# Two output rows at a time for the last image's experts, a new order on VectorE, and a later wait for the residual on TensorE

## The chip, the core and the metric

The kernel runs on one core of a Trainium2 chip. Five engines work side by side and meet only at semaphores: TensorE (PE in the rows, its weight loads PEld) multiplies matrices into PSUM, VectorE (DVE) and ScalarE (ACT) work on PSUM and SBUF, GpSimd (POOL) on SBUF, and SyncE (SP) issues DMAs. The metric is device time in microseconds (us), the median over runs.

## The reference

Four images of 64 channels and 56x56 pixels pass through four layers. What matters of them:

```python
def L0(x, weights):            # binary 3x3 convolution, partial sums of 16 taps rounded and clipped
    psum = einsum('blnt,ntc->blnc', patches(x), sign(weights))
    acc = round(clip(psum / 16, -16, 15)).sum(axis=2)
    return wrap_to_8_bits(acc) * 16 * scale
def L1(x, ...):                # attention over the 3136 pixels of an image
    q, k, v = ...              # 8, 8 and 64 channels
    return gamma * (softmax(q.T @ k) @ v) + x
def L2(x, ...):                # depthwise 3x3, BN, relu, cut; pointwise, BN, relu, cut
    y = cut(relu(bn1(depthwise(x) + dw_b)), 4.0)
    return cut(relu(bn2(pw_w @ y + pw_b)), 0.001)
def L3(x, ...):                # eight experts, two of them for each image
    probs = softmax(mean(x, axis=(2, 3)) @ router_w.T + router_b)
    top, at = top_k(probs, 2); weights = top / top.sum()
    out = silu(bn(shared_w @ x)) + x
    for e in at:
        h = silu(bn1(conv3x3(x, w1[e])))       # 64 -> 128 channels
        out += weights[e] * bn2(w2[e] @ h)     # 128 -> 64 channels
    return out
```

All of it is float32; the kernel keeps L0's exact integers in bfloat16.

## The kernel before, in words

An image lies on 128 partitions as two halves of 28 rows with 64 channels each. The program runs in stages. Round -1 sets up constants and does L0 of image 0. Then for b = 0 to 3 an attention stage of image b is followed by a round b, and a last stage does the experts of image 3. A round b holds three streams that one list of 72 blocks interleaves on every engine: L0 and the q, k and v products of image b+1 (`main_step`, `sum_step`, `qk_step`, `values`), L2 and the router of image b (`tap`, `pointwise`, `weigh_expert`), and the experts of image b-1 (`conv`, `w2`, `total`). `PLANS`, `MAINS`, `SUMS`, `QK_AT` and `V_AT` say in which block each step stands; each engine runs its own rows strictly in the order in which they are written.

L0's products, q, k and v go through a ring of two pairs of PSUM banks (`ring_banks`). TensorE may write a pair again only when the engine that empties it is through (`ring_free`): ScalarE's rounding (L673) for a main step, VectorE's `qk_left` (L1287) for q or k, VectorE's `values` (L1302) for v. A q or k is cut into three bfloat16 parts: ScalarE's `first_part` (L680), VectorE's `qk_left` (L1287), ScalarE's `second_part` (L688), VectorE's `last_third` (L1293). Within a block VectorE runs first the clips (L1238), then L2's steps (taps L1332), then `qk_left`, `last_third` of the q or k of two blocks earlier, `values` (L1302) and, every 18 blocks, `total` (L1426, L1430).

The attention's sums stand in the four banks of `acc`; `residual` (L1316, L1319) reads them, adds x1 and counts `x2_done`. In the rounds TensorE waits for `x2_done` ahead of block 0. L0 products go to `work`, not to `acc`.

In the last stage the experts run alone. A pair of steps (two expert halves) is nine blocks of a 3x3 convolution and one of `w2`. A block is two float32 matmuls of 392 columns, one for each half of 128 outputs; four records stand for it in the trace. Tap pairs use all 128 rows of the array because a second copy of the image, shifted by a pixel or a row, lies on the upper partitions; the ninth tap (L1012) runs on four 64x64 tiles. SP makes these copies (`copy_x3`, L535). ScalarE's `silu` (L733) empties each half, and `w2` (L1034) waits for both. Before the convolution stands the `shared_product` (L993), whose `shared_silu` (L725) waits until the stores of image 2 have left `shared`.

## Time and profile before

| | us |
|---|---|
| median of 3 runs | 1099.91 (1098.45 to 1100.39) |
| the profiled execution | 1099.43 |
| its span, first to last instruction | 1097.5 |

Of the span PE is busy 88%, ACT 74%, DVE 72% and POOL 14%. Every time below is from this one execution; 1.93 us of it lie outside the span. In the rows L is the line of the kernel, `xN` the instructions that a row merges, and the bracket the idle time of the engine just before, with what ended it.

### The profile page before, as it was taken

The numbers are of one execution on the slowest core, as the hardware profiler recorded it, in microseconds if no ns is written. First come the engines' busy times: TensorE is split into PE (matmuls) and PEld (weight loads), VectorE is DVE, ScalarE is ACT, GpSimd is POOL, SyncE is SP. The second block draws the span as 40 slices with busy tenths as digits, with TensorE's granted clock in tenths as the row PEclk, the third lists the DMA queues.
The fourth block names the chain that finished last, engine by engine and source line by source line (L and its number), as shares of the span: only waits on it lengthen the run. The fifth ranks groups of instructions, "written<-read, shape, count | busy, mean of one in ns | idle before, by whom it ended". The sixth has DMA issues, their size and how long they took to land.

```text
span 1097.5 us, 20461 instructions
## 1 busy us (share of the span) xinstructions
PE 963.5 (88%) x7128; PEld 402.9 (37%) x7128; DVE 787.0 (72%) x2006; ACT 816.5 (74%) x1971; POOL 151.0 (14%) x290
## 2 busy tenths in 40 slices
PE   0679699998777899998889899988889899999998
PEld 0336333333333233344443233344444333343333
DVE  7457699996866999968554999958554899965200
ACT  0477799997776899977775899976775899943311
POOL 0000045220000352210000352200000122210000
PEclk9979989998796899999999899999999899999999
DMA  7994006903435069022430668023420600002400
GB/s 240 288 317 125 20 1 239 289 1 87 132 107 124 1 210 305 14 69 77 122 77 9 129 230 268 1 54 86 128 76 9 130 1 1 2 2 56 96 15 15
DMA packets 97828, 113.98 MB, mean 104 GB/s; under 512 B 8430, under 2 KB 93950, under 8 KB 97726
## 3 DMA queue, kind: packets, MB, share of 16 engines
q1 hardware_dynamic: 95264, 109.79, 35.6%
q10 hardware_dynamic: 2462, 2.89, 0.8%
q8 instruction: 56, 0.92, 0.4%
q14 instruction: 46, 0.38, 0.1%
HBM read 51.12 MB, written 48.11 MB: 90 GB/s over the span
## 4 chain that ended last, share of the span: by engine, by line
ACT 37%; PE 34%; issue 15%; DVE 10%; DMA 1%; SPq 1%; POOL 0%; DVEq 0%; ACTq 0%; POOLq 0%
ACT probs L696 26%; PE acc L1018 12%; PE work L848 6%; ACT rounded L673 5%; PE acc L917 3%; DVE probs L1287 3%; PE acc L862 2%; ACT probs L680 2%; PE acc L1012 2%; PE acc L1034 2%; PE work L876 2%; ACT factor L701 2%; PE work L906 2%; DVE rounded L1238 1%; DVE dw_y L1332 1%
## 5 line engine op out<-in xcount | busy, mean ns | idle before, releaser
L696 ACT ACTIVATE probs<-work,neg_max 128x448 f32<-128x448 f32 (+1 forms) x700 | 434.6, 648 | 13.2 <-DVE neg_max L1254 13.2
L1254 DVE TENSOR_REDUCE neg_max<-work 128x1 f32<-128x448 f32 (+1 forms) x700 | 393.5, 616 | 8.2 <-PE work L906 8.2
L917 PE MATMUL acc<-probs,rounded 128*64 128x448 f32 (+3 forms) x1600 | 336.3, 502 | 2.3 <-POOL rounded L628 2.2
L673 ACT ACTIVATE rounded<-work 128x784 int16<-128x784 f32 x288 | 226.4, 819 | 95.3 <-PE work L848 89.3
L906 PE MATMUL work<-k,q 96*64 96x448 bf16 x1372 | 248.5, 381 | 21.2 <-ACT probs L696 9.7
L628 POOL TENSOR_TENSOR rounded<-v_bias,v_factor 128x256 f32<-128x256 f32 (+1 forms) x200 | 108.1, 561 | 816.5 <-DVE v_factor L1271 816.5
L848 PE MATMUL work<-front,w_lhs 96*64 96x392 bf16 x1152 | 161.6, 370 | 61.4 <-DVE probs L1287 22.5
L1238 DVE TENSOR_SCALAR rounded<-rounded 128x784 bf16<-128x784 int16 x288 | 101.8, 360 | 127.7 <-ACT rounded L673 126.7
L906 PEld LDWEIGHTS work<-k,q 96*64 96x64 bf16 x1372 | 78.5, 109 | 284.3 <-ACT probs L696 272.7
L696 ACT ACTIVATION_READ_ACCUMULATOR probs<-work,neg_max 128x1 f32 (+1 forms) x700 | 154.3, 220 | 0.0
L1018 PE MATMUL acc<-x_hv,chosen 128*64 128x392 f32 x768 | 153.0, 497 | 0.7 <-DVE x_pad L1319 0.6
L917 PEld LDWEIGHTS acc<-probs,rounded 128*64 128x64 f32 (+1 forms) x1600 | 117.2, 139 | 33.2 <-issue 8.3
L848 PEld LDWEIGHTS work<-front,w_lhs 96*64 96x64 bf16 x1152 | 63.7, 118 | 139.3 <-issue 48.0
L733 ACT ACTIVATE probs<-acc,chosen 128x392 f32<-128x392 f32 x64 | 43.2, 675 | 85.8 <-PE acc L1018 85.7
L862 PE MATMUL acc<-rounded,sel 128*64 128x392 bf16 x576 | 95.1, 367 | 4.8 <-DVE probs L1245 3.3
L1018 PEld LDWEIGHTS acc<-x_hv,chosen 128*64 128x64 f32 x768 | 55.8, 137 | 39.8 <-issue 31.4
L1332 DVE SCALAR_TENSOR_TENSOR dw_y<-x_pad,dw_w,dw_y 128x784 f32<-128x784 f32 x64 | 64.6, 1028 | 0.0
L1426 DVE SCALAR_TENSOR_TENSOR shared<-acc,b_gated,shared 128x392 f32<-128x392 f32 x16 | 9.8, 614 | 73.6 <-PE acc L1034 73.6
L862 PEld LDWEIGHTS acc<-rounded,sel 128*64 128x64 bf16 x576 | 36.4, 119 | 53.8 <-issue 26.8
L1287 DVE SCALAR_TENSOR_TENSOR probs<-work,qk_bias,probs 96x784 f32<-96x784 f32 x30 | 30.7, 1029 | 31.1 <-ACT probs L680 31.0
L680 ACT ACTIVATE probs<-work,qk_bias_m,part_mask 96x784 bf16<-96x784 f32 x30 | 29.8, 999 | 23.2 <-PE work L876 23.2
L1018 PE MATMUL acc<-front,chosen 128*64 128x392 f32 x256 | 45.3, 496 | 0.0
(193 smaller groups left out, 639.7 us busy)
## 6 DMA issues: line engine op xcount, KB each, us to landing
im2col<-parts SPq DMA_DIRECT2D x72, 609.0 KB, 7.7
front<-im2col SPq DMA_DIRECT2D x288, 152.2 KB, 2.8
x_hv<-x SPq DMA_DIRECT2D x24, 406.0 KB, 8.4
front<-x SPq DMA_DIRECT2D x8, 406.0 KB, 8.5
out<-shared SPq DMA_DIRECT2D x32, 98.0 KB, 2.2
xf<-in_x SPq DMA_DIRECT2D x6, 406.0 KB, 10.2
x_hv<-in_L_conv_w ACTq DMA_DIRECT2D x1, 2304.0 KB, 14.5
k<-in_L_conv_w ACTq DMA_DIRECT2D x1, 256.0 KB
```

The costliest lines, as they stand in the source:

```text
L628: pool.tensor_tensor(v_scaled[0:rows, odd, lo:hi], vt, f, ALU.mult).then_inc(v_ready, 1)
L673: act.activation(rounded[:, m % RING], ring_banks(b, "main", m), ACT.Copy).then_inc(round_done, 1)
L696: act.activation(probs[0:rows, odd, u], work[0:rows, energy_bank(t % TURN, u), 0:KEYS], ACT.Exp, bias=neg_max[0:rows, odd, u:u + 1], accum ...
L848: mm = pe.matmul(out[C * half:C * half + C, h], w0_lhs[:, g, half, :], img[:, h, :, 0:W], start=True, stop=True)
L862: mm = pe.matmul(acc[C * h:C * h + C, l0_bank(b, s), 0:CH], sel[:], clipped[:, j % RING, h], start=(g == 0), stop=(g == NPAIR - 1))
L906: mm = pe.matmul(work[r:r + C, energy_bank(t % TURN, u), 0:KEYS], queries[:, t * P + r:t * P + r + C], rhs, start=True, stop=True)
L917: mm = pe.matmul(acc[C * h:C * h + C, s, 0:n], v_scaled[0:rows, odd, u, :], probs[0:rows, odd, u, at:at + n], start=(t == 0), stop=(t == N ...
L1018: mm = pe.matmul(acc[C * part:C * part + C, CONV_BANK + half, 0:CH], chosen[:, e % 2, ex, to:to + C], taps(src, slice(0, P), at, c + NSUB ...
L1238: dve.tensor_scalar(clipped[:, m % RING], rounded[:, m % RING], QMIN, QMAX, ALU.max, ALU.min)\
L1254: dve.tensor_reduce(neg_max[0:rows, t % 2, u:u + 1], work[0:rows, energy_bank(t % TURN, u), 0:KEYS], AX.X, ALU.max, negate=True).then_inc( ...
L1287: dve.scalar_tensor_tensor(out=rest[:, i % 2], in0=ring_banks(b, "qk", i)[0:QROWS], scalar=qk_bias[:, w:w + 1], in1=h1[:, i % 2], op0=ALU. ...
L1332: dve.scalar_tensor_tensor(out=dw_y[:, r0:r0 + n], in0=src, scalar=w, in1=dw_y[:, r0:r0 + n], op0=ALU.mult, op1=ALU.add).then_inc(tap_done, 1)
```

## The change

It does three things.

**Last image's experts.** A unit is four or three pairs of output rows in each half of the image (`UNIT_PAIRS`), for one expert: 8 units in place of 8 pairs of steps. Four combinations of the input rows (planes: row 0 minus row 2, row 1 plus row 2, row 2 minus row 1, row 3 minus row 1 of a group of four) are convolved along the row only, each with its own combination of the expert's taps, and the two output rows come from sums and differences: planes 1 and 2 are copied out of PSUM (`copy_sum`), added and subtracted (`mix`), and planes 0 and 3 added to these (`row_of_pair`). A unit is six blocks of convolution and one of `w2`. GpSimd makes the planes from x3, SP copies them into `front` (16 DMAs in place of 8 of twice the size) and swaps one tap of the weights between the halves, VectorE combines the weights (`plane_weights`). The shared product reads x3 itself, on two 64x64 tiles at a time in place of four.

**VectorE's order.** `qk_left` stands ahead of L2's steps of its block, `last_third` three blocks after its q or k in place of two, and in rounds 1 and 2 the weighing of the experts in blocks 62 to 64 in place of 48 to 50.

**TensorE's wait.** `x2_done` is waited for behind block 0's main steps in place of ahead of them.

`dw_y` now has the pitch of 58, since a plane is staged in it.

```diff
+PLANES = ((0, 2), (1, 2), (2, 1), (3, 1))
+PLANE_ORDER = (1, 2, 0, 3)
+UNIT_PAIRS, UNIT_AT = (4, 3, 4, 3), (0, 4, 7, 11)
+UNIT_ORDER = ((1,), (1, 2), (2,), (0,), (0, 3), (3,))
...
-    Plan(tuple(1 + 6 * k // 5 for k in range(2 * KK)), 23, 24, 27, (29, 31), 40, 42, 44, 46, 48),
+    Plan(tuple(1 + 6 * k // 5 for k in range(2 * KK)), 23, 24, 27, (29, 31), 40, 42, 44, 46, 62),
...
+        def plane_bank(p):
+            return work[:, 1 + p] if p in (1, 2) else acc[:, CONV_BANK + p // 3]
...
+            def copy_plane(k):
+                sp.wait_ge(planes_made, k + 1)
+                for copy in range(2):
+                    for h in range(2):
+                        to = PLANE * PLANE_ORDER[k] + 1 - copy + HPAIRS * PITCH * h
+                        sp.dma_start(planes[C * copy:C * copy + C, to:to + HPAIRS * PITCH],
+                                     staged[k][C * h:C * h + C].rearrange("p y x -> p (y x)")).then_inc(planes_in[k // 2], 16)
+            def swap_taps():
+                sp.wait_ge(chosen_done, B * TOPK)
+                for h in range(2):
+                    sp.dma_start(swapped[C * h:C * h + C, :, 0, :],
+                                 chosen[C - C * h:P - C * h, (B - 1) % 2, :, 3 * HID:4 * HID]).then_inc(swap_in, 16)
...
-                    copy_x3(b)
+                    halo_x3(b)
+                    for k in range(4):
+                        copy_plane(k)
+                    swap_taps()
...
+            pool.wait_ge(x3_halo_in, 32)
+            for k, p in enumerate(PLANE_ORDER):
+                one, other = (x3_pad[:, (B - 1) % 2, y:y + HROWS - 1:2, 1:1 + W] for y in PLANES[p])
+                pool.tensor_tensor(staged[k][:, :, 1:1 + W], one, other, ALU.add if p == 1 else ALU.subtract).then_inc(planes_made, 1)
...
+            def copy_sum(k, i):
+                n = 2 * UNIT_PAIRS[k // TOPK] * W
+                act.wait_ge(unit_mm, NCOPY * k + i + 1)
+                if k > 0 and i == 0:
+                    act.wait_ge(mix_done, k)
+                act.activation(copied[:, i, 0:n], plane_bank(1 + i)[:, 0:n], ACT.Copy).then_inc(copy_done, 1)
+            def unit_silu(k):
+                ex, n, e = k % TOPK, 4 * UNIT_PAIRS[k // TOPK] * W, B - 1
+                act.wait_ge(pair_done, 2 * k + 2)
+                act.activation(pair_rows[:, k % 2, 0:n], pair_rows[:, k % 2, 0:n], ACT.Silu, ...
...
+            for m in range(UNIT_BLOCKS):
+                k, n = divmod(m, BPU)
+                if n == 1 and k > 0:
+                    unit_silu(k - 1)
+                if n in (2, 3):
+                    copy_sum(k, n - 2)
+                if m == 4:
+                    shared_silu(B, B - 1, 1)
...
-                if b >= 0:
-                    pe.wait_ge(x2_done, b + 1)
                 for m in range(BLOCKS):
                     if ahead:
                         for j in SUMS[b][m]:
                             sum_step(b, j)
                         for j in MAINS[b][m]:
                             main_step(b, j)
+                    if b >= 0 and m == 0:
+                        pe.wait_ge(x2_done, b + 1)
...
+            def unit_block(m):
+                k, i = divmod(m, BPU)
+                ex, r0, n = unit_of(k)
+                cols = 2 * n * W
...
+                if i < 2 and k > 0:
+                    pe.wait_ge(copy_done, 2 * k - 1 + i)
+                if i in (3, 4) and k > 0:
+                    pe.wait_ge(pair_done, 2 * k + i - 4)
...
+            last_shared(0)
+            for m in range(UNIT_BLOCKS):
+                unit_block(m)
+                if m == 4:
+                    last_shared(1)
+                if m % BPU == 3 and m > BPU:
+                    unit_w2(m // BPU - 1)
+            unit_w2(NUNITS - 1)
...
+            def mix(k):
+                dve.wait_ge(copy_done, 2 * k + 2)
...
+                dve.tensor_tensor(got[:, 0:n], copied[:, 0, 0:n], copied[:, 1, 0:n], ALU.add)
+                dve.tensor_tensor(got[:, n:2 * n], copied[:, 0, 0:n], copied[:, 1, 0:n], ALU.subtract).then_inc(mix_done, 1)
+            def row_of_pair(k, i):
+                dve.wait_ge(unit_mm, NCOPY * k + 3 + i)
...
+                dve.tensor_tensor(got, plane_bank(3 * i)[:, 0:n], got, ALU.add).then_inc(pair_done, 1)
...
                     for j in MAINS[b][m] if ahead else ():
                         clip(b, j)
+                    for i in QK_AT[b][m] if ahead else ():
+                        qk_left(b, i)
...
+                        if b == B - 1 and m == plan.weigh + 4:
+                            plane_weights()
-                    for i in QK_AT[b][m] if ahead else ():
-                        qk_left(b, i)
-                    for i in QK_AT[b][m - 2] if ahead and m > 1 else ():
+                    for i in QK_AT[b][m - 3] if ahead and m > 2 else ():
                         if i < LAST_K:
                             last_third(b, i)
...
+            for m in range(UNIT_BLOCKS):
+                k, n = divmod(m, BPU)
+                if n == 0 and k > 0:
+                    row_of_pair(k - 1, 1)
+                if n == 4:
+                    mix(k)
+                if n == 5:
+                    row_of_pair(k, 0)
+                if k > 1 and k % 2 == 0 and n == 4:
+                    unit_total(k // 2 - 1)
```

On TensorE in the last stage, before, after the first pair: one pair of steps (L1018 and L1012 the convolution, L1034 `w2`).

```order
L1018 MATMUL acc<-front,chosen 64x392 [waits silu_done]
L1018 MATMUL acc<-front,chosen 64x392
L1012 MATMUL acc<-front,chosen 64x392 x4
L1018 MATMUL acc<-front,chosen 64x392 x8
L1018 MATMUL acc<-front,chosen 64x392 [waits silu_done]
L1018 MATMUL acc<-front,chosen 64x392 x5
L1034 MATMUL acc<-probs,chosen 64x392 [waits silu_done]
L1034 MATMUL acc<-probs,chosen 64x392
```

The same place now, unit 1 (L1216 and L1210 the six blocks, L1229 `w2` of unit 0; `rounded` holds the combined weights).

```order
L1216 MATMUL work<-front,rounded 64x448 [waits copy_done]
L1216 MATMUL work<-front,rounded 64x448
L1210 MATMUL work<-front,rounded 64x448 [waits copy_done]
L1210 MATMUL work<-front,rounded 64x448 x3
L1216 MATMUL work<-front,rounded 64x448 x2
L1216 MATMUL acc<-front,rounded 64x448 [waits pair_done]
L1216 MATMUL acc<-front,rounded 64x448
L1229 MATMUL acc<-probs,chosen 64x448 [waits sum_done,silu_done]
L1229 MATMUL acc<-probs,chosen 64x448
L1210 MATMUL acc<-front,rounded 64x448 [waits pair_done]
L1210 MATMUL acc<-front,rounded 64x448 x3
L1216 MATMUL acc<-front,rounded 64x448 x2
```

Ten blocks have become seven, the blocks on four tiles (rows with four matmuls) two in place of one, and the waits for ScalarE alone have become waits for ScalarE's copies and VectorE's rows.

On VectorE in round 1, before, around the first `values` (L1302; L1332 a tap, L1287 `qk_left`, L1293 `last_third`).

```order
L1332 SCALAR_TENSOR_TENSOR dw_y<-x2_pad,dw_w,dw_y 128x784 [waits tap_done]
L1293 TENSOR_TENSOR q9<-probs 96x2x392 [waits qk_h2]
L1302 SCALAR_TENSOR_TENSOR v_bias<-work,gamma,bv_gamma 128x192 [waits v_mm]
L1302 SCALAR_TENSOR_TENSOR v_bias<-work,gamma,bv_gamma 128x128
L1426 SCALAR_TENSOR_TENSOR shared<-acc,b2_gated,shared 128x392 [waits sh_done,gated_done,w2_mm]
```

The same place now (L1488 a tap, L1449 `last_third`, L1458 `values`, L1643 and L1647 the two halves of `total`).

```order
L1488 SCALAR_TENSOR_TENSOR dw_y<-x2_pad,dw_w,dw_y 128x14x56 [waits tap_done]
L1458 SCALAR_TENSOR_TENSOR v_bias<-work,gamma,bv_gamma 128x192 [waits v_mm]
L1458 SCALAR_TENSOR_TENSOR v_bias<-work,gamma,bv_gamma 128x128
L1643 SCALAR_TENSOR_TENSOR shared<-acc,b2_gated,shared 128x392 [waits sh_done,gated_done,w2_mm]
L1647 SCALAR_TENSOR_TENSOR shared<-x3,stat,shared 128x392 [waits sum_done]
L1394 TENSOR_SCALAR rounded<-rounded 128x784 [waits round_done]
L1449 TENSOR_TENSOR q9<-probs 96x2x392 [waits qk_h2]
```

`values` no longer stands behind the last third of q; that has moved behind `total` and a clip.

On TensorE at the start of round 0, before, behind the attention's last product (L848 a main step).

```order
L848 MATMUL work<-front,w0_lhs 64x392 [waits round_done,x2_done]
L848 MATMUL work<-front,w0_lhs 64x392 x3
L848 MATMUL work<-front,w0_lhs 64x392 [waits round_done,tile_in0]
L848 MATMUL work<-front,w0_lhs 64x392 x3
L848 MATMUL work<-front,w0_lhs 64x392 [waits round_done]
```

The same place now (L945 a main step).

```order
L945 MATMUL work<-front,w0_lhs 64x392 [waits round_done]
L945 MATMUL work<-front,w0_lhs 64x392 x3
L945 MATMUL work<-front,w0_lhs 64x392 [waits round_done,tile_in0]
L945 MATMUL work<-front,w0_lhs 64x392 x3
L945 MATMUL work<-front,w0_lhs 64x392 [waits round_done,x2_done]
```

The wait for the residual has moved from main step 2 to main step 4. In rounds 1 and 2 it has moved behind two main steps that wait for `sh_done`.

## Rows read from the trace of the kernel before

**Rows 1.** Stages: engine busy times, then TensorE's clock, DMA share, GB/s

```profile
core 0: us, PE busy (x) PEld busy (x) DVE busy (x) ACT busy (x) POOL busy (x), PEclk, DMA share, GB/s
330.00:359.60 29.60, 21.55 (x176) 9.90 (x172) 19.44 (x53) 17.03 (x23) 0.00 (x0) 0.65 0.51 107
478.50:605.00 126.50, 111.01 (x989) 53.62 (x980) 78.28 (x170) 88.30 (x116) 0.00 (x0) 1.00 0.29 77
1035.00:1097.50 62.50, 57.26 (x370) 21.86 (x368) 6.26 (x10) 12.66 (x18) 0.00 (x0) 0.97 0.07 17
```

**Rows 2.** Timeline of TensorE in the last stage: start us, us, instruction

```profile
1080.81 0.89 PE L1012 MATMUL acc<-front,chosen 64*64 64x392 f32 x8
1081.63 4.83 PE L1018 MATMUL acc<-front,chosen 128*64 128x392 f32 x28
1086.29 0.83 PE L1034 MATMUL acc<-probs,chosen 128*64 128x392 f32 x4
1086.95 0.83 PE L1018 MATMUL acc<-front,chosen 128*64 128x392 f32 x4
1087.70 0.89 PE L1012 MATMUL acc<-front,chosen 64*64 64x392 f32 x8
```

**Rows 3.** Timeline at the start and the end of the last stage

```profile
1035.18 1.55 PE L993 MATMUL work<-front,sh_cut 64*64 64x392 f32 x16
1039.36 1.90 ACT L725 ACTIVATE shared<-work,vecs,bn_scale 128x784 f32<-128x784 f32 x2 [5.05 <-DMA out<-shared]
...
1092.16 0.88 PE L1034 MATMUL acc<-probs,chosen 128*64 128x392 f32 x4 [0.78 <-ACT probs L733]
1093.75 0.63 DVE L1430 SCALAR_TENSOR_TENSOR shared<-x,stat,shared 128x392 f32<-128x392 f32 x1
```

**Rows 4.** Groups of one shape: busy us, mean ns, idle before

```profile
L696 ACT ACTIVATE probs<-work,neg_max 128x448 f32<-128x448 f32 x672 | 417.4, 649 | 13.2 <-DVE neg_max L1254 13.2
L673 ACT ACTIVATE rounded<-work 128x784 int16<-128x784 f32 x288 | 226.4, 819 | 95.3 <-PE work L848 89.3 <-PE acc L862 4.9
L733 ACT ACTIVATE probs<-acc,chosen 128x392 f32<-128x392 f32 x64 | 43.2, 675 | 85.8 <-PE acc L1018 85.7
L725 ACT ACTIVATE shared<-work,vecs,bn_scale 128x784 f32<-128x784 f32 x8 | 7.6, 1000 | 6.5 <-DMA out<-shared 5.0 <-PE work L993 1.4
L1293 DVE TENSOR_TENSOR q<-probs 96x784 bf16<-96x784 f32 x16 | 15.4, 965 | 0.0
L1319 DVE TENSOR_TENSOR x_pad<-acc,x_pad 128x224 f32<-128x224 f32 x4 | 1.5, 383 | 0.0
L1426 DVE SCALAR_TENSOR_TENSOR shared<-acc,b_gated,shared 128x392 f32<-128x392 f32 x16 | 9.8, 614 | 73.6 <-PE acc L1034 73.6
```

**Rows 5.** What makes and moves planes: GpSimd's groups, then timeline, then DMA window

```profile
L645 POOL TENSOR_TENSOR xf<-xf,parts 128x504 f32<-128x504 f32 x6 | 6.6, 1107 | 0.5
L645 POOL TENSOR_TENSOR xf<-xf,parts 128x336 f32<-128x336 f32 x6 | 4.8, 802 | 0.0
...
1009.25 10.63 SPq L535 DMA_DIRECT2D front<-x  x8
1024.78 0.16 DVE L1408 COPY chosen<-table 128x3 f32 x1
...
1009.00:1027.00 18.00, 17.94 (x114) 7.07 (x112) 6.69 (x27) 6.72 (x12) 0.00 (x0) 1.00 0.96 207
```

**Rows 6.** Timeline of round 1: a v, a q and another v

```profile
516.26 0.96 DVE L1293 TENSOR_TENSOR q<-probs 96x784 bf16<-96x784 f32 x1
517.96 0.52 PE L848 MATMUL work<-front,w_lhs 96*64 96x392 bf16 x4 [1.05 <-DVE v_bias L1302]
521.20 1.03 DVE L1287 SCALAR_TENSOR_TENSOR probs<-work,qk_bias,probs 96x784 f32<-96x784 f32 x1 [1.46 <-ACT probs L680]
522.28 0.52 PE L848 MATMUL work<-front,w_lhs 96*64 96x392 bf16 x4 [1.70 <-DVE probs L1287]
548.58 0.86 PE L848 MATMUL work<-front,w_lhs 96*64 96x392 bf16 x8 [0.34 <-DVE v_bias L1302]
```

**Rows 7.** Timeline of round 0: its start, and the first q

```profile
258.74 1.52 PE L848 MATMUL work<-front,w_lhs 96*64 96x392 bf16 x8 [1.96 <-DVE x_pad L1319]
282.30 1.03 DVE L1332 SCALAR_TENSOR_TENSOR dw_y<-x_pad,dw_w,dw_y 128x784 f32<-128x784 f32 x1
284.32 0.53 PE L848 MATMUL work<-front,w_lhs 96*64 96x392 bf16 x4 [2.12 <-DVE probs L1287]
```

**Rows 8.** Timeline of TensorE in round -1: two waits for v

```profile
72.48 1.52 PE L848 MATMUL work<-front,w_lhs 96*64 96x392 bf16 x8 [1.03 <-DVE v_bias L1302]
...
120.62 0.86 PE L848 MATMUL work<-front,w_lhs 96*64 96x392 bf16 x8 [1.17 <-DVE v_bias L1302]
```

More of the change, by code:

```diff
@@ L272, in build @@
         h1, h2 = halves[:, 0:2], halves[:, 2:4]
+        pool_flat = probs[:].rearrange("p a u n -> p (a u n)")
+        pair_rows = pool_flat[:, 4 * CH:4 * CH + 4 * UNIT].rearrange("p (a n) -> p a n", a=2)
+        copied = pool_flat[:, 4 * CH + 4 * UNIT:4 * CH + 6 * UNIT].rearrange("p (a n) -> p a n", a=2)
         neg_max = sb("neg_max", [P, 2, NE])
@@ L411, in ring_free @@
                 return
-            at = RINGS[b].index((kind, i)) - 2
+            at = RINGS[b].index((kind, i)) - (2 if b < B else 1)
             if at < 0:
@@ L779, in _ @@
                 image_round(b)
-            for i in range(2):
-                shared_silu(B, B - 1, i)
-            for i in range(NCONV):
-                silu(B - 1, i)
+            shared_silu(B, B - 1, 0)
+            for m in range(UNIT_BLOCKS):
[6 more added lines that the diff above has]
+                    shared_silu(B, B - 1, 1)
+            unit_silu(NUNITS - 1)
         @block.tensor
@@ L1078, in _, with last_shared @@
                 image_round(b)
-            e = B - 1
-            shared_product(B, e, 0)
-            shared_product(B, e, 1)
-            for m in range(BLOCKS):
-                conv(e, m)
-                if m % BPP == 2 and m > BPP:
-                    w2(B, e, m // BPP - 1)
-            w2(B, e, NPAIRS - 1)
+            def last_shared(i):
+                e = B - 1
+                if i == 0:
+                    pe.wait_ge(pooled_done, e + 1)
+                ring_free(B, "shared", i)
+                out = ring_banks(B, "shared", i)
+                for k in range(2):
+                    for h in range(2):
+                        rows, n = slice(C * h, C * h + C), (k + h) % 2
+                        at = ROWS * (2 * i + n)
+                        mm = pe.matmul(out[rows, n], sh_cut[rows], x3[rows, e % 2, at:at + ROWS, 1:1 + W], start=True, stop=True)
+                mm.then_inc(sh_mm, 1)
@@ new lines, in unit_w2 @@
+            def unit_w2(k):
+                e, (ex, _, n) = B - 1, unit_of(k)
+                pe.wait_ge(silu_done, e * NCONV + k + 1)
+                if ex == 0:
+                    pe.wait_ge(sum_done, e * NSUB + k // TOPK)
+                for h in range(2):
+                    src = pair_rows[:, k % 2, 0:4 * n * W].rearrange("p (j h r x) -> p h r j x", j=2, h=2, x=W)[:, h]
+                    mm = pe.matmul(acc[C * h:C * h + C, W2_BANK, 0:2 * n * W], chosen[:, e % 2, ex, AT_W2:AT_W2 + C], src,
+                                   start=(ex == 0), stop=(ex == 1))
+                mm.then_inc(w2_mm, 1)
@@ new lines, in unit_total @@
+            def unit_total(c):
+                e, at, n = B - 1, UNIT_AT[c], UNIT_PAIRS[c]
+                dve.wait_ge(w2_mm, e * NPAIRS + TOPK * (c + 1))
+                if c == 0:
+                    dve.wait_ge(gated_done, e + 1)
+                if c % 2 == 0:
+                    dve.wait_ge(sh_done, e * 2 + c // 2 + 1)
+                res = shared[:].rearrange("p s n -> p (s n)")[:, 2 * at * W:2 * (at + n) * W]
+                dve.scalar_tensor_tensor(out=res, in0=acc[:, W2_BANK, 0:2 * n * W], scalar=b2_gated[:, e % 2, 1:2],
+                                         in1=res, op0=ALU.add, op1=ALU.add).then_inc(sum_done, 1)
+                dve.wait_ge(sum_done, e * NSUB + c + 1)
+                rows = res.rearrange("p (r x) -> p r x", x=W)
+                dve.scalar_tensor_tensor(out=rows, in0=x3[:, e % 2, 2 * at:2 * (at + n), 1:1 + W], scalar=stat[:, e % 2, 3:4],
+                                         in1=rows, op0=ALU.mult, op1=ALU.add).then_inc(final_done, 1)
@@ L1488, in image_round @@
                     total(e, NSUB - 1)
[L1490 removed]
+            dve.wait_ge(zeros_built, 12)
             image_round(-1)
@@ L1497, in _ @@
                 image_round(b)
-            for c in range(NSUB):
-                total(B - 1, c)
+            for m in range(UNIT_BLOCKS):
[8 more added lines that the diff above has]
+                    unit_total(k // 2 - 1)
+            row_of_pair(NUNITS - 1, 1)
+            unit_total(NU - 1)
 def kernel(**inputs):
```

133 lines of the change are left out of this document (108 added, 25 removed).

## The prediction

> **What bounds the kernel now.** I read the stages first, for what each engine does in them: in round 1 TensorE is busy for 111.01 of 126.5 us, and in the last stage for 57.26 of 62.5 us, at a granted clock of 1.00 and 0.97, while VectorE and ScalarE work 6.26 and 12.66 us of the last stage [rows 1]. So the last stage is TensorE's from its first product to the last `w2`, and what shortens TensorE's own work there shortens the span. Then the timeline of TensorE, for one pair of the last stage [rows 2], and the two ends of that stage [rows 3]; the groups by shape, for what ScalarE and VectorE will need for their new operations [rows 4]; GpSimd, SP and the DMA share around 1009 to 1027, for the planes [rows 5]; and the timelines of the rounds for the idle time of TensorE that a reordering could take away [rows 6 to 8].
>
> **The experts on TensorE.** From one four-tile block to the next a pair takes 1087.70 - 1080.81 = 6.89 us; an ordinary block of 392 columns takes 1086.95 - 1086.29 = 0.66 [rows 2]. Around the four-tile block there is more: the block ahead of it takes 1087.70 - 1086.95 = 0.75 and it itself 1081.63 - 1080.81 = 0.82, so that one change of tiles and back costs 0.09 + 0.16 = 0.25 [rows 2]. A unit has seven blocks of 448 or 336 columns, 392 on average, and makes this change twice, as the new order on TensorE shows: 7 x 0.66 + 2 x 0.25 = 5.12 us. Scaled by columns, a unit of 448 is 7 x 0.754 + 0.5 = 5.78 and one of 336 is 4.46. Eight units in place of eight pairs: 8 x (6.89 - 5.12) = 14.2 us less.
>
> The Trainium skill (TensorEngine Tiling (Array Packing), Key Properties) says that a change of the tiling mode drains TensorE, which speaks against this change, since it doubles the changes per unit; the 0.25 us agrees that something is lost, and without that loss the sum would be 4 us better.
>
> Three things are added. The shared product runs 16 records in 1.55 us on four tiles [rows 3], so each half of it (8 records) has four 64x64 matmuls at a time; on two tiles at a time I take twice that, 1.5 us more, with none at one end (if the second half falls into waits) and 4.6 more, three times 1.55, at the other (if the two tiles run one after the other). The end is longer: after the last block come the last `row_of_pair`, a silu over 672 elements and a smaller `w2` and `total`; the pass and the longer silu less the shorter rest make +0.45. And ScalarE and VectorE now work in the loop.
>
> **The loop of ScalarE and VectorE.** Per unit they form a chain: silu, two copies, two `mix`, two `row_of_pair`, and again silu. No row shows the copies or the mix, so I bound them by neighbours [rows 4]. Silu: the step from 392 to 784 elements costs 1000 - 675 = 325 ns, 0.829 ns an element, hence 1.09 us for 896. A copy of 448: 819 - 336 x 0.829 = 0.54 at the low end (L673), 0.649 at the high end (the exponential of 448). A `row_of_pair` adds PSUM to SBUF as L1319 does: 383 ns at 224, and from there to L1293's 965 at 784 is 1.04 ns a column, hence 0.62 at 448; the high end is L1426, 614 at 392, or 0.67. A mix half: 965 - 336 x 1.04 = 0.62. From the start of L1430 less the 0.614 of the operation ahead of it, VectorE starts 0.1 us after `w2` ends (1092.16 + 0.88 = 1093.04) [rows 3, 4]; two such handoffs make 0.2. Together 1.09 + 1.08 + 1.24 + 1.24 + 0.2 = 4.85 for 448, and by the same slopes 4.0 for 336. Every second unit has a `total` on VectorE, 0.67 or 0.56 a unit: 5.5 and 4.6 a unit against TensorE's 5.78 and 4.46. So TensorE sets the pace in the big units and the loop barely in the small ones: 4 x 5.78 + 4 x 4.6 = 41.5, 0.4 more than TensorE's 41.0; I add 0.3 for the first unit's fill. The low bound is no wait at all. At the high end, with long copies and rows and four handoffs of 0.2, a unit takes 6.43 and 5.68, together 48.4, 7 us more.
>
> **Planes and weights in time.** SP's copies start at 1009.25, when x3 is done [rows 5]; now the halo's rows go first (I take 3 us, to 1012.1), then GpSimd makes four planes of 784 elements: from 802 ns at 336 and 1107 at 504 a slope of 1.815 ns, so 1.61 us each, until 1018.6. The bytes stay 16 x 208 KB = 3.33 MB, at 207 GB/s [rows 5] 16 us from about 1014 to 1030. The swap stands on SP behind the planes, and its weights are ready after L1408 of 1024.78, so it lands at about 1031; after it `plane_weights` has seven small operations, 2.7 us at the 383 ns of the nearest small row [rows 4]: ready at 1033.7. TensorE needs them at 1035.18 + 1.5 = 1036.7 [rows 3]. Three microseconds of cover, so this costs nothing; without the cover every later microsecond is one of the end. The first part of `plane_weights` stands on VectorE among L2's last steps, outside TensorE's path. In the last stage the `shared_silu`, which waits for the stores until 1039.36 [rows 3], is off TensorE's path, as before.
>
> The sum for the experts: -14.2 + 1.5 + 0.45 + 0.4 + 0.3 = -11.55, rounded to -11.5.
>
> **VectorE's order.** In round 1 a `last_third` of 0.96 us at 516.26 runs ahead of `values`, and TensorE's main step then waits 1.05 for `v_bias`; the new order puts `values` ahead of it. Two later v's cost 0.34 each, one at 548.58 and one at 577.49 like it [rows 6]. At most 0.96 + 0.34 + 0.34 = 1.64, twice for rounds 1 and 2: 3.3. The moved `qk_left` gains nothing there: the wait of 1.70 at 522.28 ends with an L1287 that itself waited 1.46 for ScalarE [rows 6]. In round 0 a tap of 1.03 at 282.30 stands ahead of it, and TensorE waits 2.12 [rows 7]: up to 1.0. In round -1 `values` costs waits of 1.03 and 1.17 [rows 8]; up to 0.96 of each, 1.9. Moving the weighing takes VectorE's small operations out of the middle of a round and puts them near its end, where I see 2 to 3 us of room before the next attention; I cost it at nothing, and at +1 us a round if the room is not there, since the last v then stands behind it and TensorE's attention behind that.
>
> **TensorE's wait.** In round 0 the first two main steps, 1.52 us, wait 1.96 for `residual` (L1319) [rows 7]. They now run ahead of that wait: up to 1.5. Queued behind the moved wait is all of the block's convolution work and L2's, which needs x2 anyway. In rounds 1 and 2 the two main steps wait for `sh_done`, later than x2, so nothing changes; no row lets it lose there more than the main steps' own length.
>
> The potential is 3.3 + 1.0 + 1.9 + 1.5 = 7.7 us. All of it passes if nothing else is late; none of it, or a loss of 2, if ScalarE, which empties the ring for the main steps, holds up the next one instead. ScalarE's roundings (L673) waited 89.3 us for TensorE's main steps over the whole run [rows 4], so mostly it is ScalarE that has time. The full value is therefore the nearer end, but some of what is won will be waited out at the next step of the ring; I take two thirds, -5.1.
>
> **Sum.** 1099.43 (1097.5 of span and 1.93 around it, 0.5 below the median) - 11.5 - 5.1 = 1082.8 us.
>
> **Rivals.**
> - The loop sets the pace of the units. For: 4.6 against 4.46 in the small units, operations with no row of their own. Against: TensorE's 5.78 in the big ones. Price: half-way to the high bound, (0.7 + 7)/2 = 3.9 in place of 0.7, thus 1086.0.
> - The planes come late. For: pieces half as long, a DMA share of 0.96 already [rows 5]. At half the speed the 16 us become 32, the weights are ready at 1049.7, 13 us late: 1095.8. Against: the bytes are the same, and a run of 3.2 KB a partition is still a long one. It starts to count when the copies take over 19 us.
> - The new order gives nothing, since the ring waits for ScalarE in turn: 1087.9. For: ScalarE ended the wait of 1.70 at 522.28 by way of L1287. Against: in the rows where `v_bias` ended the wait VectorE came last.
> - Slower than before: the units' waits lower TensorE's clock. In round 0, from 330 to 359.6, TensorE was busy 21.55 of 29.6 us and its granted clock was 0.65, against 1.00 in round 1 with 111.01 of 126.5 [rows 1]. If the eight units ran at 0.65, their 41.0 us would be 63.1: 1082.8 + 22.1 = 1104.9. It decides from a mean clock of 41.0/(41.0 + 16.6) = 0.71 downwards. Against: 0.97 in the present last stage, and a busy share that should stay above 90%.
>
> The Trainium skill (Perfetto Trace Analysis, Matmul Optimizations) says that the matmul engine scales its power with its utilization and matmuls should therefore run back to back; the rows of round 0 agree, and by that rule the last of these rivals would come true if the loop opened gaps between the blocks.
>
> **Chances.** The forecast 0.58, the loop 0.16, the order for nothing 0.11, the planes 0.09, the clock 0.06. About 0.2% (2.2 us) is what a measurement of this kernel can tell from no change. Only the clock case is slower; planes at half speed would still leave 3.6 us, planes slower still would come out at no change. So faster 0.91, same 0.04, slower 0.05. The range: downwards all of the order's 7.7 and no added waits, and the shared product for half its price, 1099.43 - 14.2 + 0.75 + 0.45 - 7.7 = 1078.7, and 2 us more for a smaller cost of switching; upwards the loop and the order's case together reach 1087.9 + 3.2 = 1091.1, and I add 1 for the planes: 1077 to 1092.
>
> **What would show it.** In the profile after: a period of 5.8 us for big and 4.5 for small units on TensorE, with waits for `copied` and `pair_rows` below 0.3 us a unit; a last stage of about 51 us at a clock of 0.95 or more; the first unit starting within 1 us of the end of the first shared product, without a wait for planes or weights; no wait for `v_bias` above 0.3 at the main steps of rounds -1, 1 and 2; the first main step of round 0 directly behind the attention. It would be wrong if the units' period is above 6 us with waits for ScalarE or VectorE, if the first unit waits for a DMA, or if a round is as long as before though its `v_bias` waits are gone.

## The result, and the profile after

The changed kernel takes 1072.12 us (median of 4, 1070.45 to 1073.46) against 1099.18 in the same comparison: a ratio of 0.9758 (95%: 0.9738 to 0.9778), 27 us less. The forecast was 1082.8 with a range of 1077 to 1092: 16.6 us less were forecast and 27 came, so the sign was right, the gain 10 us short and the time below the range. The profiled execution took 1071.84, with a span of 1070.0.

By stage, the kernel before; columns as in [rows 1]: rounds -1, 0, 1 and 2, and the last stage. A round runs from the end of the last product of the attention ahead of it (round -1 from the start of the span) to the first product of the next attention, the last stage from its shared product to the end of the span.

```profile
0.00:135.70 135.70, 83.63 (x794) 47.26 (x794) 80.58 (x236) 73.34 (x91) 2.46 (x30) 0.92 0.68 200
256.78:357.26 100.48, 76.81 (x615) 33.61 (x614) 69.89 (x157) 72.78 (x94) 0.00 (x0) 0.76 0.49 123
478.49:602.87 124.38, 110.09 (x982) 53.27 (x974) 76.41 (x166) 87.70 (x115) 0.00 (x0) 1.00 0.29 78
723.93:851.34 127.41, 111.79 (x983) 54.07 (x974) 76.43 (x166) 88.99 (x116) 0.00 (x0) 0.99 0.28 76
1035.18:1097.50 62.32, 57.08 (x370) 21.85 (x368) 6.26 (x10) 12.66 (x18) 0.00 (x0) 0.97 0.07 17
```

The same five of the changed kernel.

```profile
0.00:132.45 132.45, 78.64 (x794) 44.35 (x794) 81.17 (x238) 72.67 (x91) 2.63 (x32) 0.97 0.70 205
252.63:347.01 94.38, 68.38 (x615) 30.88 (x614) 69.57 (x157) 72.62 (x94) 0.00 (x0) 0.87 0.51 131
467.43:590.21 122.78, 109.72 (x983) 52.95 (x974) 76.40 (x166) 87.72 (x115) 0.00 (x0) 1.00 0.30 79
711.26:835.40 124.14, 109.74 (x983) 52.89 (x974) 76.41 (x166) 89.00 (x116) 0.00 (x0) 1.00 0.30 78
1018.34:1070.00 51.66, 45.36 (x306) 14.04 (x304) 22.76 (x42) 16.95 (x26) 0.00 (x0) 0.99 0.09 21
```

The last stage is 10.7 us shorter; round -1 3.3, round 0 6.1, round 1 1.6, round 2 3.3; the four attentions make 2.6 between them, round 3 nothing. Round 0 is the row to look at: the same 615 products, but 8.4 us less busy time, at a granted clock of 0.87 in place of 0.76, while idle time in the round (span less busy) went from 23.7 to 26.0 us. Round -1 is the same: 794 products, 5.0 us less busy. Over the whole page TensorE's busy time fell by 31.0 us (963.5 to 932.5), 11.7 of it in the last stage, and its idle time rose by 3.5. In the rounds idle time was won in 1 and 2 alone, 1.2 us in each.

Where the clock is low, before and after (same columns), in round 0 and the start of the attention behind it; first before:

```profile
257.00:268.00 11.00, 8.44 (x48) 3.41 (x50) 6.36 (x14) 6.07 (x8) 0.00 (x0) 0.54 0.48 131
284.00:300.00 16.00, 13.53 (x96) 5.59 (x97) 11.36 (x21) 10.84 (x14) 0.00 (x0) 0.57 0.33 89
336.00:371.00 35.00, 27.55 (x158) 10.99 (x156) 24.01 (x57) 22.14 (x48) 2.73 (x4) 0.56 0.26 53
```

After:

```profile
255.00:265.00 10.00, 8.83 (x62) 3.87 (x60) 6.60 (x17) 7.54 (x10) 0.00 (x0) 0.66 0.63 167
285.00:303.00 18.00, 13.84 (x116) 6.52 (x112) 14.11 (x27) 15.97 (x20) 0.00 (x0) 0.74 0.48 131
336.00:360.00 24.00, 16.25 (x106) 6.10 (x104) 18.53 (x41) 14.92 (x39) 2.73 (x4) 0.64 0.03 6
```

The same places are low, but less so. What the lower level (1.2 GHz) costs stands in single rows: the two main steps behind the residual's wait, eight records, took 1.52 us at 258.74 [rows 7], at a granted clock of 0.50, and such a pair takes 0.86 now, at 254.59, at 1.00. The second row is the first main step behind q:

```profile
254.59 0.86 PE L945 MATMUL work<-front,w_lhs 96*64 96x392 bf16 x8 [1.17 <-DVE x_pad L1475]
...
277.54 0.53 PE L945 MATMUL work<-front,w_lhs 96*64 96x392 bf16 x4 [1.39 <-DVE probs L1443]
```

Waits of TensorE by what ended them (total, times, longest), before and then after.

```profile
PE work L848 <- DVE probs L1287: 22.5, 19, 2.1
PE work L848 <- ACT rounded L673: 12.1, 32, 1.6
PE work L848 <- DVE v_bias L1302: 6.3, 10, 1.2
```

```profile
PE work L945 <- DVE probs L1443: 23.5, 19, 2.1
PE work L945 <- ACT rounded L749: 13.4, 32, 1.6
PE work L945 <- DVE v_bias L1458: 2.6, 5, 0.7
```

The waits for `v_bias` fell by 3.7 us; those for `qk_left` and ScalarE's rounding rose by 2.3. A faster TensorE that reaches the same ring earlier would do that; no run separates it.

The last stage, changed kernel, timeline of TensorE:

```profile
1018.34 1.53 PE L1187 MATMUL work<-x,sh_cut 64*64 64x392 f32 x8
1019.81 0.98 PE L1216 MATMUL work<-front,rounded 128*64 128x448 f32 x4
...
1024.68 1.54 PE L1187 MATMUL work<-x,sh_cut 64*64 64x392 f32 x8 [0.41 <-ACT shared L801]
1026.15 0.98 PE L1216 MATMUL acc<-front,rounded 128*64 128x448 f32 x4
...
1037.63 0.73 PE L1216 MATMUL work<-front,rounded 128*64 128x336 f32 x4
...
1042.21 0.92 PE L1216 MATMUL work<-front,rounded 128*64 128x448 f32 x4
...
1047.92 0.92 PE L1216 MATMUL work<-front,rounded 128*64 128x448 f32 x4
...
1053.82 0.73 PE L1216 MATMUL work<-front,rounded 128*64 128x336 f32 x4
...
1062.55 0.79 PE L1216 MATMUL acc<-front,rounded 128*64 128x336 f32 x4
1064.92 0.79 PE L1229 MATMUL acc<-probs,chosen 128*64 128x336 f32 x4 [1.59 <-ACT probs L824]
```

ScalarE, then VectorE, in a unit (their timelines; L819 a copy, L824 the silu, L1610 half a mix, L1618 a row):

```profile
1050.71 0.55 ACT L819 ACTIVATE probs<-work 128x448 f32<-128x448 f32 x1 [0.23 <-PE work L1216]
1054.70 1.14 ACT L824 ACTIVATE probs<-probs,chosen 128x896 f32<-128x896 f32 x1 [3.44 <-DVE probs L1618]
```

```profile
1051.83 0.62 DVE L1610 TENSOR_TENSOR probs<-probs 128x448 f32<-128x448 f32 x1
1053.15 0.62 DVE L1618 TENSOR_TENSOR probs<-acc,probs 128x448 f32<-128x448 f32 x1 [0.71 <-PE acc L1210]
```

A unit holds the `w2` of the unit ahead of it. Where that is of its own size, a unit of 448 columns takes 5.90 us (1047.92 to 1053.82) and one of 336 takes 4.58 (1037.63 to 1042.21). VectorE's row waits for TensorE (0.71), and no row of TensorE between 1026.15 and 1063.34 shows a wait: TensorE sets the pace, in the small units too.

### The profile page after: what moved, and what is told of

Its sections match the earlier page's. It is cut to its first block, busy times and chain, and to the rows that moved or that the text cites. A ratio compares the mean times of both kernels' runs of the same rounds, so it can differ in the third digit from the quotient of the medians.

```text
span 1070.0 us, 20415 instructions
## 1 busy us (share of the span) xinstructions
PE 932.5 (87%) x7064; PEld 387.3 (36%) x7064; DVE 810.1 (76%) x2049; ACT 819.8 (77%) x1979; POOL 157.9 (15%) x296
## 4 chain that ended last, share of the span: by engine, by line
ACT 37%; PE 35%; issue 14%; DVE 9%; DMA 3%; SPq 1%; POOL 0%; DVEq 0%; ACTq 0%; POOLq 0%
ACT probs L772 26%; PE acc L1114 9%; PE work L945 6%; ACT rounded L749 4%; PE acc L1014 3%; PE acc L959 3%; DVE probs L1443 3%; ACT probs L756 3%; PE work L973 2%; PE work L1003 2%; PE acc L1108 2%; ACT factor L777 2%; PE acc L1130 2%; DMA front<-im2col 1%; DVE dw_y L1488 1%
## 5 line engine op out<-in xcount | busy, mean ns | idle before, releaser
L772 ACT ACTIVATE probs<-work,neg_max 128x448 f32<-128x448 f32 (+1 forms) x700 | 434.6, 648 | 10.7 <-DVE neg_max L1410 10.7
L1003 PE MATMUL work<-k,q 96*64 96x448 bf16 x1372 | 247.1, 379 | 23.1 <-ACT probs L772 10.7
L945 PE MATMUL work<-front,w_lhs 96*64 96x392 bf16 x1152 | 152.9, 353 | 59.9 <-DVE probs L1443 23.5
L945 PEld LDWEIGHTS work<-front,w_lhs 96*64 96x64 bf16 x1152 | 60.7, 114 | 132.8 <-issue 40.0
L959 PE MATMUL acc<-rounded,sel 128*64 128x392 bf16 x576 | 90.3, 350 | 6.5 <-DVE probs L1401 3.3
L809 ACT ACTIVATE probs<-acc,chosen 128x392 f32<-128x392 f32 x48 | 32.4, 674 | 45.7 <-PE acc L1114 45.6
L1488 DVE SCALAR_TENSOR_TENSOR dw_y<-x_pad,dw_w,dw_y 128x784 f32<-128x784 f32 x64 | 64.6, 1028 | 0.0
L764 ACT ACTIVATE probs<-probs,part_mask 96x784 bf16<-96x784 f32 x32 | 30.3, 946 | 7.9 <-DVE probs L1443 7.9
L973 PE MATMUL work<-x_pad,wqk 64*64 64x392 f32 x240 | 27.5, 534 | 7.5 <-ACT rounded L749 3.6
```

The lines of the kernel that those rows point to most:

```text
L772: act.activation(probs[0:rows, odd, u], work[0:rows, energy_bank(t % TURN, u), 0:KEYS], ACT.Exp, bias=neg_max[0:rows, odd, u:u + 1], accum ...
L945: mm = pe.matmul(out[C * half:C * half + C, h], w0_lhs[:, g, half, :], img[:, h, :, 0:W], start=True, stop=True)
L959: mm = pe.matmul(acc[C * h:C * h + C, l0_bank(b, s), 0:CH], sel[:], clipped[:, j % RING, h], start=(g == 0), stop=(g == NPAIR - 1))
L1003: mm = pe.matmul(work[r:r + C, energy_bank(t % TURN, u), 0:KEYS], queries[:, t * P + r:t * P + r + C], rhs, start=True, stop=True)
L1488: dve.scalar_tensor_tensor(out=dw_y[:, r0:r0 + n], in0=src, scalar=w, in1=dw_y[:, r0:r0 + n], op0=ALU.mult, op1=ALU.add).then_inc(tap_done, 1)
```

## The experiments

**Theories.** Clock: the waits that were removed, or broken up, had lowered TensorE's granted clock in rounds -1 and 0; most of the unforeseen gain is clock. Waiting: the removed waits themselves are the gain, and they were priced too low. Ratios are to the kernel before, with the 95% interval; times are medians.

**One part each.** `a_only` is the changed kernel with these lines back as they were, so only the last stage is new; `order_and_wait` is the kernel before with them changed; `wait_only`, `third_only`, `qk_left_only` and `weigh_only` have one each of them.

```diff
-                if b >= 0:                                             # wait
-                    pe.wait_ge(x2_done, b + 1)
+                    if b >= 0 and m == 0:
+                        pe.wait_ge(x2_done, b + 1)
...
-                    for i in QK_AT[b][m - 2] if ahead and m > 1 else ():  # third
+                    for i in QK_AT[b][m - 3] if ahead and m > 2 else ():
...
+                    for i in QK_AT[b][m] if ahead else ():             # qk_left, now ahead of L2's steps
+                        qk_left(b, i)
...
-    Plan(..., 40, 42, 44, 46, 48),                                      # weigh
+    Plan(..., 40, 42, 44, 46, 62),
```

> The changed last stage alone; VectorE's order and TensorE's wait as in the kernel before. Both theories: the last stage 51.7 us in place of 62.3, so about 10.7 us less and 1088.5 us in all. Clock theory (the rest of the gain is TensorE's granted clock in rounds -1 and 0, given back by the removed waits): rounds -1 to 2 as long as before within 1 us, granted clock there 0.92 and about 0.75. Rival (the new layout of dw_y or the setup shifts the rounds): round -1 or 0 shorter by more than 2 us.

Measured 1087.69, 0.9907 (0.9875 to 0.9939), about 10 us less; its last stage took 51.09, round -1 135.07 at a clock of 0.92, round 0 102.89 at 0.77. That round is 2.4 us longer than in the kernel before, less than two executions of one kernel differ there (2.95, below): the planes and the new pitch gain nothing in the rounds.

> VectorE's order and TensorE's wait alone, the last stage as before. Both theories: 16.8 us less than before, 1082.4 us; if the parts don't act on one another. Clock theory: TensorE's busy time in rounds -1 and 0 falls by some 5 and 8 us at the same count of matmuls, its waits hardly. Rival (the waits themselves were the gain): busy time unchanged, waits less by 9 us.

Measured 1083.64, 0.9881 (0.9848 to 0.9914): 13 us less, where 16.8 were expected. With the last stage alone that makes 23 of the 27 us; the intervals together allow the gap. Rounds -1 and 0:

```profile
0.00:132.92 132.92, 78.80 (x794) 44.56 (x795) 81.01 (x236) 72.67 (x91) 2.46 (x30) 0.97 0.70 204
253.20:346.95 93.75, 67.84 (x614) 30.18 (x614) 69.26 (x157) 72.07 (x94) 0.00 (x0) 0.89 0.52 132
```

Busy time is down by 4.8 and 9.0 us, as the clock theory had it, and idle time up by 2.0 and 2.2, where the waiting theory had 9 us less.

> Only TensorE's wait for the residual moved. Waiting theory: at most 1.5 us less, all of it at the start of round 0; 1097.7 us. Clock theory: the start of round 0 gets the full clock sooner, another 1 to 3 us, so 1095 to 1097 us, with a granted clock of over 0.72 in the first 43 us of round 0.

Measured 1092.55, 0.9961 (0.9942 to 0.9980): 4 us (2.2 to 6.4 by the interval), more than the whole wait of 1.96 that it moves. Round 0 took 96.83 at 0.84.

> Only the last third of q and k one block later. Waiting theory: at most 3.3 us in rounds 1 and 2 and 1.9 in round -1, by the waits for v_bias: 1094 us or more. Clock theory: round -1 alone gives 3 us or more with a granted clock above 0.92, so 1092 us or less.

Measured 1087.02, 0.9911 (0.9881 to 0.9941), 10 us (6.5 to 13.1 by the interval): the largest part. Rounds -1, 0 and 1 of its profiled execution, with 1084.39 us the fastest of four:

```profile
0.00:131.18 131.18, 77.98 (x794) 44.05 (x795) 80.63 (x236) 72.67 (x91) 2.46 (x30) 0.97 0.70 207
251.20:349.00 97.80, 71.17 (x615) 31.21 (x615) 69.80 (x157) 72.27 (x94) 0.00 (x0) 0.84 0.50 126
469.33:591.77 122.44, 109.71 (x983) 52.98 (x975) 76.54 (x166) 87.68 (x115) 0.00 (x0) 1.00 0.30 79
```

In round 1, at full clock before and after, it gives 1.9 us, close to the 1.64 of waits counted ahead. In round -1, where waits of 2.2 stood, this execution gives 4.5 us, all of it busy time (5.65); the table further down shows that other executions give less.

> Only the first subtraction of q and k ahead of L2's steps. Waiting theory: up to 1.0 us less, in round 0. What the three runs so far leave over for it and the weighing (13.4 for all, 10.0 for the last third, 4.5 for the wait) is a loss of about 1 us: 1096 to 1099 us.

> Only the weighing of the experts in rounds 1 and 2 moved from block 48 to 62. Waiting theory: nothing, or 1 us a round more where the last v comes later, so 1097 to 1099 us. Clock theory: rounds 1 and 2 run at 1.00 and 0.99 already, so nothing either; a change in the attention behind them would speak for a third cause.

Measured 1099.22, 1.0008 (0.9989 to 1.0026), and 1098.94, 1.0005 (0.9987 to 1.0024): nothing, both. Taken out of the changed kernel, one at a time and together, they are worth nothing either:

> The changed kernel with the first subtraction of q and k behind L2's steps again. Alone that edit was worth nothing (0.2 us, within the interval). If the parts add up: 1072 us. If it helps only together with the others, by a better filled round 0: 1074 us or more, with a granted clock in round 0 below 0.87.

> The changed kernel with the weighing in block 48 again. Alone worth nothing. If the parts add up: 1072 us; rounds 1 and 2 as long as in the changed kernel (122.8 and 124.1) within 0.5 us.

> The changed kernel without both, so only the last stage, TensorE's wait and the last third. If the parts add up: 1072 us. From the sum of the single runs (last stage 9.4, wait 4.5, last third 10.0 less): 1075 us counted from 1099; below 1071 would mean that the other two cost something.

Measured 1073.29 (0.9771), 1074.13 (0.9759) and 1071.97 (0.9758), with intervals that hold the changed kernel's 0.9758. The gain is the last stage, the later last third and the later wait.

**Work without purpose in the idle time.** Matmuls whose result nobody reads fill TensorE's waits in round 0; no wait of another engine gets shorter by them. By the ring's order the condition holds for five main steps, thirty matmuls, and not for seven as the expectation says.

```diff
             def main_step(b, m):
...
+                at = RINGS[b].index(("main", m)) - 2
+                if b == 0 and at >= 0 and RINGS[b][at][0] == "qk":
+                    for _ in range(6):
+                        pe.matmul(acc[0:C, CONV_BANK + 1, 0:CH], w0_lhs[:, 0, 0, :], ...
```

> The kernel before, with six matmuls of 392 columns whose result nobody reads ahead of the seven main steps of round 0 that wait for a q or k: no wait of any other engine is shortened. Clock theory: they run in TensorE's idle time and keep the granted clock of round 0 above 0.76; round 0 gets 2 to 6 us shorter (1091 to 1095 us) although TensorE has more to do. Waiting theory: round 0 as long as before, or up to 3 us longer where six of them outlast the wait (1097 to 1100 us).

Measured 1095.74, 0.9964 (0.9948 to 0.9980), 3 to 4 us less. But its profiled execution doesn't bear out the reason (rounds 0 and 2):

```profile
256.42:356.49 100.07, 76.36 (x644) 34.53 (x644) 69.52 (x157) 72.30 (x94) 0.00 (x0) 0.85 0.49 123
722.92:848.64 125.72, 110.10 (x982) 53.16 (x974) 76.42 (x166) 88.93 (x116) 0.00 (x0) 1.00 0.29 77
```

Round 0 has a clock of 0.85 in place of 0.76 and is only 0.4 us shorter, for the fillers take time too. Of the 2.8 us by which the span is shorter, 1.7 lie in round 2, where there are no fillers: it ran at 1.00 in this execution and at 0.99 in the kernel before's. So this run doesn't show that fillers pay in the old order.

> The same matmuls in the changed kernel, whose round 0 runs at a clock of 0.87. Clock theory: round 0 2 to 4 us shorter than the changed kernel's 94.4, so 1068 to 1070 us. Waiting theory: 1072 us or more.

Measured 1067.84, 0.9726 (0.9689 to 0.9763); round 0 took 91.10 at 0.94, 3.3 us less with more work. With fillers at the ends of rounds -1 and 0 as well:

> The kernel with fillers in round 0, and more of them where rounds -1 and 0 end: 4 ahead of each of the last two sums, 6 ahead of the last k, and 6 (in another bank) behind the last v. Clock theory: the stretch of 0.64 at the end of round 0 and of 0.77 at the end of round -1 shortens, another 2 to 4 us, so 1064 to 1066 us. Waiting theory: no gain, 1068 us or more, as the fillers delay the last sums.

Measured 1067.48, 0.9731 (0.9707 to 0.9756), between what the two theories had. Neither stood beside the changed kernel, so the three were run side by side:

> The changed kernel itself, on one chip with the two kernels with fillers: 1072 us (0.976 of before).

> Fillers in round 0 at the waits for q and k, as before. Clock theory: 3 to 5 us less than the changed kernel beside it, by round 0 alone. Waiting theory: no less.

> With the fillers at the ends of rounds -1 and 0 too. If these help: at least 1 us less than the fillers in round 0 alone; the first pair of runs, 1067.5 and 1067.8 us, speaks for no difference.

Measured 1074.78, 0.9787 (0.9766 to 0.9809); 1071.22, 0.9750 (0.9726 to 0.9773); and 1067.90, 0.9724 (0.9709 to 0.9739). Fillers in round 0 alone are not told apart from none here: round 0 took 92.36 at 0.91, but round -1 of the same execution, where they don't act, took 135.82 at 0.90; with the ends filled too the kernel is 6.9 us faster than the changed kernel beside it, with intervals that don't meet. It beats both kernels. Its round 0:

```profile
253.84:343.89 90.05, 69.73 (x665) 32.49 (x666) 69.33 (x157) 71.91 (x94) 0.00 (x0) 0.98 0.54 137
```

That is 50 records more than the changed kernel's round 0 had and 4.3 us less time, at 0.98 in place of 0.87.

The repeated changed kernel is a control of its own. Its profiled execution has a span of 1077.0, 7 us above the first, of the same code. Round 0 and the attention behind it there:

```profile
254.64:351.97 97.33, 73.78 (x616) 32.57 (x615) 69.59 (x157) 72.45 (x94) 0.00 (x0) 0.81 0.50 127
351.97:473.25 121.28, 116.88 (x757) 42.72 (x761) 111.89 (x304) 115.77 (x379) 40.49 (x70) 0.94 0.38 120
```

5.4 us of busy time more in round 0 alone, at 0.81: so much does the clock move by itself from one execution to the next. One execution of each kernel therefore shows little. All profiled executions together, each round with the same products but for the fillers:

| round, and what stands in it | executions | us | TensorE busy | clock |
|---|---|---|---|---|
| 0, order and wait of before (before, `a_only`, `qk_left_only`, `weigh_only`) | 4 | 100.1 to 102.9 | 75.5 to 78.0 | 0.76 to 0.78 |
| 0, one of the two changed (`wait_only`, `third_only`) | 2 | 96.8 and 97.8 | 70.9 and 71.2 | 0.84 and 0.84 |
| 0, both changed, without fillers (the changed kernel twice, `order_and_wait`, `wait_and_third`, `after_no_qk_left`, `after_no_weigh`, `idle_round1` below) | 7 | 93.8 to 97.9 | 67.8 to 74.8 | 0.79 to 0.89 |
| 0, both changed, with fillers (the four of these above) | 4 | 90.0 to 92.4 | 68.5 to 71.1 | 0.91 to 0.98 |
| -1, last third as before (the four of the first line, `wait_only`, `fill_before`) | 6 | 135.0 to 135.7 | 82.2 to 83.6 | 0.92 to 0.94 |
| -1, last third later, without fillers there (the seven of the third line, `third_only`, `fill_after` twice) | 10 | 130.8 to 135.8 | 78.0 to 85.2 | 0.90 to 0.97 |

In round 0 the ranges of the old order, of both changes and of both with fillers don't meet. On the mean, both changes make it 5.3 us shorter, with 6.0 us less busy time and 0.8 us more idle time, and busy time falls as the clock rises: the gain there is clock and not waiting. In round -1 the ranges do meet. The mean gain is 2.2 us, again in busy time, but no more than the waits of 2.2 that stood there; the changed kernel's 3.3 and the 4.5 of `third_only` are partly a lucky execution. So is part of round 2: with the later last third it takes 125.2 to 125.8 us in the other executions, not 124.14.

**Idle time where there was none.** Round 1 runs at 1.00. There the experts' convolution is cut to two of nine blocks:

```diff
             def conv(e, m):
...
+                if e == 0 and n not in HALF_DONE:
+                    return
...
-                                   ... start=(tap == 0), stop=(tap == 3))
+                                   ... start=(tap == 0 or e == 0), stop=(tap == 3))
```

> The changed kernel, in whose round 1 the experts' convolution is left out but for one tap block of each half (2 of 9 blocks), so that TensorE has idle time there as in round 0; the results of image 0 aren't the reference's. Clock theory (idle time of TensorE in a round lowers its granted clock): round 1, at 1.00 so far, runs below 0.92, with main steps of 0.86 us beside those of 0.52, and saves clearly less than the 37 us (56 blocks of 0.66) that are left out. Rival (the low clock belongs to the start of the program, whatever TensorE does): 1.00 as before.

Measured 1067.14 in its one execution, at 1065.4 of span. Round 1, and eight microseconds of it:

```profile
470.32:585.82 115.50, 86.02 (x727) 38.31 (x719) 75.51 (x166) 86.76 (x115) 0.00 (x0) 0.90 0.32 84
```

```profile
514.00:522.00 8.00, 6.75 (x34) 2.92 (x32) 4.33 (x11) 5.44 (x8) 0.00 (x0) 0.50 0.44 118
```

```profile
517.65 0.87 PE L945 MATMUL work<-front,w_lhs 96*64 96x392 bf16 x4
```

The clock of round 1 fell from 1.00 to 0.90, with stretches at 0.50 in which a main step's four records take 0.87 in place of 0.53. About 37 us of products are gone (56 blocks of 0.66) and only 23.7 us of busy time: the remaining work takes some 13 us more than it did. By an estimate from these rows the clock accounts for at most 9 of them (a tenth below 1.00 is a fifth of 115.5 us at the lower level, and 0.34 of each 0.87 is lost there); the rest stays open. The round is 7.3 us shorter. In every other execution here round 1 has 1.00, so the rival, that the low clock belongs to the program's start, falls. The Trainium skill (TensorE: Matmul & The Clock Gate, Part 1: The HAM clock gate) calls the throttled state the default one, which activity releases; this run agrees, 1.00 with the experts' products between the waits and 0.90 without them.

## Why the prediction fell short

- **The step that failed** is the section on VectorE's order and TensorE's wait: it priced a wait of TensorE at its own length and had no term for the length of the products around it. It had -5.1; the two parts together measured -13 (9.4 to 16.7 by the interval). The waits did shrink about as counted: those for v from 6.3 to 2.6, the one for q from 2.12 to 1.39 (277.54), the residual's from 1.96 to 1.17, together 5.2. But TensorE's idle time in rounds -1 to 2 did not fall with them, it rose by 1.6 us, as other waits grew. What fell is its busy time at equal counts, by 5.0 us in round -1 and 8.4 in round 0, and in round 0 the table of executions shows that this is the granted clock. The row for it, 0.65 in 330 to 359.6 [rows 1], was read as a danger for the last stage only, not as a loss already there that the change could give back. The range had the same gap: its lower end counted all 7.7 us of waits, and no clock.
- The two thirds were not the error: 5.2 of 7.7 us of waits went. In round 1, where the clock was full before and after, three waits for v (1.05 and twice 0.34) became one of 0.52, idle time fell by 1.2 and the round by 1.6, with a potential of 1.64. So no wait for `v_bias` above 0.3 was a sign that did not come: 0.52 was left in rounds 1 and 2, and 0.73 in round -1.

```profile
506.37 0.52 PE L945 MATMUL work<-front,w_lhs 96*64 96x392 bf16 x4 [0.52 <-DVE v_bias L1458]
```

- The last stage: -11.5 was forecast, -10.7 came. The mechanism held, but the units' sum came out near by luck. TensorE's own work is 0.12 us a unit longer than forecast (5.90 for 5.78, 4.58 for 4.46), so eight units make 41.9 in place of 41.0; and the 0.7 for the loop and the fill, which no row shows, covered most of that. The change of tiles was the term: the block behind a four-tile block is longer too (0.80 from 1028.73 to 1029.53, 0.75 for the next), so a change and back costs 0.31 and not 0.25. Also, the 4 us that the prediction gives for this loss are the new units' alone; the pairs of before pay 8 x 0.25 = 2 of them already. Up to the last `w2` the pairs of before took 54.7 us (from the end of the shared product, 1036.7, to 1091.4 [rows 3]) and the units 41.6 (1019.81 to 1063.34 less 1.9 for the second shared half): 13.1 less, where 14.2 - 0.7 = 13.5 was forecast. The shared product's halves took 1.53 each, twice the four tiles' time, as forecast, and the second waited 0.41 for ScalarE, which the sum had no term for. The end is 6.66 us from the last block to the span's end, against 6.12: +0.54 for +0.45.
- The loop's rival didn't happen. Silu 1.14 for 1.09, copy 0.55 for 0.54, mix half and row 0.62 for 0.62: the neighbours in [rows 4] priced operations that the trace of before didn't have to within 5%.
- Planes and weights came in time, by the path that was forecast (rows of GpSimd, SP and VectorE below). GpSimd's four planes took 1.55 and 1.85 us each, in two rows of two (1.61 was forecast), and SP issued the copies without a pause. From the first issue at 996.59 to the last plane's landing at 1013.89 it was 17.3 us, for 16. The swap landed 0.4 us behind that, at 1014.33 (1 us was forecast), and ended VectorE's wait at 1014.42. The weights were ready at 1017.16, 2.7 us ahead of the first unit; 3.0 were forecast.

```profile
994.99 3.10 POOL L733 TENSOR_TENSOR x_pad<-x 128x784 f32<-128x784 f32 x2 [41.87 <-DMA x<-x]
998.05 3.70 POOL L733 TENSOR_TENSOR dw_y<-x 128x784 f32<-128x784 f32 x2
```

```profile
996.59 5.69 SPq L594 DMA_DIRECT2D front<-x_pad  x8
1002.32 5.34 SPq L594 DMA_DIRECT2D front<-dw_y  x8
1008.62 1.30 SPq L601 DMA_DIRECT2D rounded<-chosen  x2
```

```profile
1014.42 0.61 DVE L1596 COPY rounded<-chosen 64x256 f32<-64x256 f32 x2 [3.46 <-DMA rounded<-chosen]
...
1016.87 0.29 DVE L1600 TENSOR_SCALAR rounded<-rounded 128x256 f32<-128x256 f32 x1
```

- The clock's rival, which had it slower, had the mechanism that decided and the wrong place and sign: the units ran at a granted clock of 0.99, without gaps, and the rounds gained.
- `qk_left` and the weighing were rightly costed at nothing in rounds 1 and 2; the 1.0 us for `qk_left` in round 0 can't be told from nothing.

What stays open: whether round -1 gained more than its waits, since the executions differ there by 5 us; where the 3 us of the fillers in the kernel before came from; and the attentions' 2.6 us, which no step priced and which are no more than executions of one kernel differ there (121.28 and 120.42 us for the attention behind round 0).

## What to carry to other kernels

Look at the granted clock of each stage before pricing a wait. In round 0 here, at 0.76, closing gaps gave back more than the gaps; in round 1, at 1.00, no more than the gaps; and opening gaps in round 1 cost clock. Compare busy time at equal instruction counts and granted clocks, over several executions: one trace can mislead by 3 us in a round of this kernel. Where an order can't be tightened further, products without use in the waits of a stage with low clock can pay for themselves, as they did in the changed kernel; measure them beside the kernel they are added to.
